# Cross maxima and self maxima in the same two PSUM banks, taking turns

## The diff under test

The units of both kinds are put into one list, in the order in which VectorE takes them, and a unit goes to bank 2 or 3 by its place in that list. TensorE waits ahead of a unit for the reduction of the unit two places before it. Bank 5 is used by the turned maxima and the projections alone, and the two waits that ordered cross units and turned maxima in it are dropped or moved to point 58.

```diff
--- before.py
+++ after.py
@@ -298,6 +298,20 @@
 
             n, a = (s + 1, p - A_FROM) if p >= A_FROM else (s, 64 - A_FROM + p)
             return (n, a) if item(n)[0] else (None, None)
+
+        MAXIMA = []
+        for s_ in SLOTS:
+            for p_ in range(POINTS):
+                n_, a_ = maxima_at(s_, p_)
+                if n_ is not None:
+                    MAXIMA.append(("a_used", 64 * n_ + a_))
+                if item(s_ - 1)[0] and p_ in XA_AT:
+                    MAXIMA.append(("xa_used", 16 * (s_ - 1) + XA_AT.index(p_)))
+        MAXIMA_AT = {unit: i for i, unit in enumerate(MAXIMA)}
+
+        def bank_a(kind, u):
+
+            return BANK_A[MAXIMA_AT[kind, u] % 2]
 
         def unit_a(a):
             return a // 16 % 2, a // 4 % 4, 4 * (a // 32) + a % 4
@@ -971,6 +985,13 @@
                     ins = mm(PS[:, BANK_B[p % 2], :], identb[:, :], MBT[:, kt, :], start=False)
                 ins.then_inc(S["b_ready"], 1)
 
+            def bank_a_free(kind, u):
+
+                at = MAXIMA_AT[kind, u]
+                if at >= 2:
+                    used, before = MAXIMA[at - 2]
+                    pe.wait_ge(S[used], before + 1)
+
             def maxima_of(n, a):
 
                 u = 64 * n + a
@@ -984,9 +1005,8 @@
                 if a == 32:
                     pe.wait_ge(S["q_high"], 224 * (n + 1))
                     pe.wait_ge(S["k_high"], 192 * (n + 1))
-                if u >= 2:
-                    pe.wait_ge(S["a_used"], u - 1)
-                mm(PS[:, BANK_A[a % 2], :], QZs[n % 2][i][:, j, P * t:P * t + P], KSs[n % 2][:, j, :]).then_inc(
+                bank_a_free("a_used", u)
+                mm(PS[:, bank_a("a_used", u), :], QZs[n % 2][i][:, j, P * t:P * t + P], KSs[n % 2][:, j, :]).then_inc(
                     S["a_ready"], 1)
 
             def values_of(n, grp, part):
@@ -1038,13 +1058,10 @@
                     pe.wait_ge(S["xk_in"], 64 * (n + 1))
                     pe.wait_ge(S["x_in0"], 96 * (n + 1))
                     pe.wait_ge(S["x_in"], 96 * (n + 1))
-                if u:
-                    pe.wait_ge(S["xa_used"], 16 * n + u)
-                if XA_AT[u] > M_TURN[0] and XA_AT[u - 1] < M_TURN[0] and item(n + 2)[0]:
-                    pe.wait_ge(S["a_mT"], 2 * (n + 2) + 1)
+                bank_a_free("xa_used", 16 * n + u)
                 for jj in range(2):
                     j = 2 * quarter + jj
-                    ins = mm(PS[:, BANK_1, 2 * NC * jj:2 * NC * jj + 2 * NC], QX[:, j, P * t:P * t + P],
+                    ins = mm(PS[:, bank_a("xa_used", 16 * n + u), 2 * NC * jj:2 * NC * jj + 2 * NC], QX[:, j, P * t:P * t + P],
                              KCZ[:, j, :, :].rearrange("p i n -> p (i n)"))
                 ins.then_inc(S["xa_ready"], 1)
 
@@ -1275,8 +1292,6 @@
                     if n is not None:
                         maxima_of(n, a)
                     if item(s + 1)[0] and p == M_TURN[0]:
-                        if l1:
-                            pe.wait_ge(S["xa_used"], 16 * n1 + sum(x < p for x in XA_AT))
                         if s + 1:
                             pe.wait_ge(S["a_mT"], 2 * (s + 1))
                         parts_turned(m3h[:, 0], BANK_1, S["a_m"], 2 * (s + 1), S["a_mTps"], 24)
@@ -1322,6 +1337,8 @@
                         if p in XA_AT:
                             cross_maxima(n1, XA_AT.index(p))
                         if p == XM_TURN:
+                            if item(s + 1)[0]:
+                                pe.wait_ge(S["a_mT"], 2 * (s + 1) + 1)
                             parts_turned(m3x, BANK_1, S["xa_m"], n1, S["xa_mTps"])
                     if l2:
                         quad, k = divmod(p, 5)
@@ -1561,10 +1578,10 @@
 
                     if 64 * n + a >= 2:
                         dve.wait_ge(S["a_used"], 64 * n + a - 1)
-                    v.tensor_tensor_reduce(biased[:, a % 2, :], PS[:, BANK_A[a % 2], :], MB[:, t, :], 1.0, TAKEN, ALU.add, ALU.max,
+                    v.tensor_tensor_reduce(biased[:, a % 2, :], PS[:, bank_a("a_used", 64 * n + a), :], MB[:, t, :], 1.0, TAKEN, ALU.add, ALU.max,
                                            mneg[:, t, 2 * j + i:2 * j + i + 1]).then_inc(S["a_used"], 1)
                     return
-                v.tensor_reduce(mneg[:, t, 2 * j + i:2 * j + i + 1], PS[:, BANK_A[a % 2], :], AX.X, ALU.max,
+                v.tensor_reduce(mneg[:, t, 2 * j + i:2 * j + i + 1], PS[:, bank_a("a_used", 64 * n + a), :], AX.X, ALU.max,
                                 negate=True).then_inc(S["a_used"], 1)
 
             def over_sums(chain, bank, half, k, ON_, rec_):
@@ -1716,7 +1733,8 @@
                             t, quarter = u // 4, u % 4
                             dve.wait_ge(S["xa_ready"], 16 * n1 + u + 1)
                             v.tensor_reduce(mnegx[:, t, 4 * quarter:4 * quarter + 4],
-                                            PS[:, BANK_1, 0:4 * NC].rearrange("p (j n) -> p j n", n=NC), AX.X,
+                                            PS[:, bank_a("xa_used", 16 * n1 + u), 0:4 * NC].rearrange(
+                                                "p (j n) -> p j n", n=NC), AX.X,
                                             ALU.max, negate=True).then_inc(S["xa_used"], 1)
                         if p == XA_AT[15] + 1:
                             dve.wait_ge(S["xa_used"], 16 * n1 + 16)
```

## The computation

```python
s = jnp.einsum('bqhd,bkhd->bhqk', q, k) * scale          # self: 512 x 512 for each head
s = jnp.where(mask, s, jnp.finfo(s.dtype).min)           # layer 1 only
a = jax.nn.softmax(s, axis=-1)
...
sc = jnp.einsum('bqhd,bkhd->bhqk', qc, kc) * scale       # cross: 512 x 77 for each head
ac = jax.nn.softmax(sc, axis=-1)
```

## The kernel as it stood

| | |
|---|---|
| time, median of 3 runs | 1866.88 us (1864.38 to 1871.68) |
| profiled execution, its own time | 1873.56 us |
| profiled execution, its span | 1871.5 us |
| TensorE matmuls busy | 1421.5 us, 76% |
| VectorE busy | 1132.1 us, 60% |
| ScalarE busy | 928.6 us, 50% |
| self maxima of layers 2 and 3 (L1567) | 512 reductions, 687 ns each |
| self maxima of layer 1 with the mask (L1564) | 256 operations, 689 ns each |
| cross maxima (L1718) | 192 reductions, 473 ns each |

### One profiled run, no edit

How to read it: one execution, slowest core, us unless ns; L and a number is a source line. 1 busy time by engine, 2 the same in 40 slices (tenths; PEclk the granted TensorE clock), 3 DMA queues, 4 the chain that set the end, 5 groups by cost and what they waited for, 6 DMA issues and landing times.

```text
span 1871.5 us, 29505 instructions
## 1 busy us (share of the span) xinstructions
PE 1421.5 (76%) x10550; PEld 624.8 (33%) x10550; DVE 1132.1 (60%) x4006; ACT 928.6 (50%) x1711; POOL 503.6 (27%) x642
## 2 busy tenths in 40 slices
PE   4125567676664479999999989999999898998745
PEld 3113445453231123333333333333333333333212
DVE  2422768695662587776757676777677767662221
ACT  0002445363551025646666766666666666676422
POOL 2011333232244530523231423233232323201100
PEclk9655565657766579999999999999999999999766
DMA  5123221201000110202020202121111212101010
GB/s 194 41 34 41 29 38 23 32 3 18 1 1 22 36 37 3 57 17 43 12 46 6 53 12 49 19 40 26 34 33 27 37 23 38 22 8 28 11 19 6
DMA packets 62306, 56.93 MB, mean 30 GB/s; under 512 B 25147, under 2 KB 57883, under 8 KB 61720
## 3 DMA queue, kind: packets, MB, share of 16 engines
q1 hardware_dynamic: 49488, 40.82, 11.5%
q0 software_dynamic: 12672, 14.23, 4.2%
HBM read 9.10 MB, written 1.05 MB: 5 GB/s over the span
## 4 chain that ended last, share of the span: by engine, by line
PE 40%; DVE 9%; issue 8%; ACT 6%; POOL 4%; DMA 3%; SPq 1%; POOLq 0%; DVEq 0%
PE PS L913 36%; PE PS L954 4%; DMA room<-room 3%; DVE minus_max L1567 3%; ACT hidden L703 2%; POOL room L648 2%; DVE cross_minus_max L1718 1%; DVE out_normed L1547 1%; ACT probs L696 1%; DVE ctx_keys_stacked L1564 1%; ACT x_normed L684 1%; POOL x_normed L582 1%; POOL room L586 1%; ACT h_channels L684 1%; DVE stats L1535 1%
## 5 line engine op out<-in xcount | busy, mean ns | idle before, releaser
L696 ACT ACTIVATE probs<-PS 128x512 f32<-128x512 f32 x768 | 450.1, 595 | 334.1 <-PE PS L913 328.2
L1567 DVE TENSOR_REDUCE minus_max<-PS 128x1 f32<-128x512 f32 x512 | 347.1, 687 | 202.3 <-PE PS L913 200.1
L913 PE MATMUL PS<-room 128*128 128x512 bf16 (+1 forms) x776 | 286.2, 383 | 5.3 <-DVE minus_max L1567 4.0
L913 PE MATMUL PS<-probs,values 128*32 128x256 f32 (+1 forms) x4096 | 278.2, 373 | 2.6 <-ACT probs L753 2.5
L500 POOL TENSOR_TENSOR rstd<-ve,minus_half 128x4 f32<-128x4 f32 x48 | 49.2, 1026 | 815.5 <-DVE ve L1542 815.0
L1564 DVE CUSTOM_DVE_ANT_0 ctx_keys_stacked<-PS,self_bias 128x512 bf16<-128x512 f32 x256 | 172.2, 689 | 87.6 <-PE PS L913 85.1
L703 ACT ACTIVATE hidden<-PS 77x512 f32<-77x512 f32 x192 | 114.0, 594 | 79.1 <-PE PS L913 78.5
L913 PEld LDWEIGHTS PS<-probs,values 128*32 128x32 f32 (+1 forms) x4096 | 88.4, 123 | 151.1 <-issue 94.7
L913 PE MATMUL PS<-k_stacked,q_stacked 48*64 48x64 bf16 (+1 forms) x704 | 92.5, 287 | 55.2 <-DMA k_stacked<-qk_parts 24.5
L913 PE MATMUL PS<-ctx_keys_stacked,room 128*128 128x154 bf16 (+1 forms) x640 | 74.1, 240 | 66.8 <-DVE cross_minus_max L1718 31.9
L1718 DVE TENSOR_REDUCE cross_minus_max<-PS 128x4 f32<-128x308 f32 x192 | 90.8, 473 | 45.0 <-PE PS L913 41.9
(11 more groups left out here) (211 smaller groups left out, 2380.8 us busy)
## 6 DMA issues: line engine op xcount, KB each, us to landing
k_stacked<-qk_parts POOLq DMA_DIRECT2D x144, 32.0 KB, 3.2
room<-qk_parts SPq DMA_DIRECT2D x144, 32.0 KB
room<-qk_parts POOLq DMA_DIRECT2D x144, 32.0 KB, 3.4
room<-room SPq DMA_DIRECT2D x72, 64.0 KB
room<-room POOLq DMA_DIRECT2D x72, 64.0 KB, 4.7
weights<-in_wpack SPq DMA_DIRECT2D x1, 4480.0 KB
q_stacked<-qk_parts SPq DMA_DIRECT2D x48, 64.0 KB
k_stacked<-qk_parts SPq DMA_DIRECT2D x48, 64.0 KB
```

What stands on the lines that cost most here:

```text
L696: a_.activation(GP[:, 4 * (grp % 2) + p % 4, :], PS[:, BANK_B[p % 2], :], ACT.Exp).then_inc(S["b_exp"], 1)
L913: return t_.matmul(o, a, m, start=start, stop=stop, **kw)
L1567: v.tensor_reduce(mneg[:, t, 2 * j + i:2 * j + i + 1], PS[:, BANK_A[a % 2], :], AX.X, ALU.max, negate=True).then_inc(S["a_used"], 1)
```

## Forecast, written ahead of the run

The prediction took VectorE as the limit in the later half of points 35 to 55. It added 10 us for ten slots and subtracted 3 us for the turn: 1866.9 + 10 - 3 = 1874 us, range 1861 to 1888 us.

## Measured

Slower: a run takes 0.73% more time than it did.

The changed kernel takes 1882.28 us (median of 9 runs, 1876.43 to 1888.01), the kernel before 1868.58 us (median of 9 runs): a ratio of 1.0073, with a 95% interval of 1.0060 to 1.0087. The change makes the kernel slower by 13.7 us. Its profiled execution took 1885.96 us, with a span of 1884.1 us.

The account below looks back on a forecast made before the run.

Parts of the forecast that it names:

- Where VectorE is the limit: Later half of points 35 to 55: VectorE, busy 13.51 of 14.30 us, would idle 0.2 to 0.3 us per close pair.
- The size per slot: In ten slots with both kinds of units: about five close pairs each, estimated at 1.0 us a slot.
- this queue: At odd points, products with the values would wait behind the late self matmul; included in the 1.0 us a slot.
- The gain at the turn: At point 47 the half maxima's turn no longer waits for the last cross reduction: at most 7.7 us, 3 us counted.
- a cross unit still waits for the cross unit before it: Where both kinds alternate, each has one bank, so TensorE's stops ahead of cross matmuls stay; no separate size given.
- the side that was forecast: Whole kernel: slower, 1874 us from 1866.9 us; slower by over 0.5% had chance 0.40, faster by over 0.5% 0.10.
- the likeliest case, within 0.5%: Whole kernel: time within 0.5% of the kernel before, chance 0.50.

## Looking back

### Why the prediction was right in direction and short in size

**The cause.** The kernel runs in slots of 64 points. In ten of them, the full slots, TensorE makes at 16 of the points 35 to 55 a self unit (128 queries by 512 keys) and a cross unit, and VectorE reduces first the one and then the other to row maxima; in the last two slots there are cross units alone. The change slows the kernel because a self matmul now waits for the self reduction of the point before it, wherever cross units stand between the self units: two kinds that alternate over two banks have one bank each. Put alone into the kernel before, with all its banks kept, that wait made it 1893.9 us against 1868.8, a ratio of 1.0145. Nine full slots took 845.9 us with it against 826.0, with equally many falls of TensorE's clock (three), and 845.3 us with the change. The change is only 13.7 us slower on the whole because the last two slots took 9.0 us less.

**Where VectorE is the limit.** The prediction said that VectorE bounds the later half of the points 35 to 55, and that it would idle for the round trip of release, matmul and next reduction, 0.2 to 0.3 us at each pair of points that follow closely. That is what the trace shows, at slightly less: self reductions that followed cross ones after 0.39 us follow after 0.57 us, 0.18 us later.

**The size per slot.** This is the step that failed most: 1.0 us a slot, 10 us in all. From point 35 to its end a slot lost 1.4 to 2.1 us where TensorE's clock fell in both kernels or in neither (0.4 us at point 41, 0.3 at 43, 1.2 from point 50 on). At the odd points 41, 53 and 55 the loss is 0.4 us, and the 0.18 us of a pair is only half of that. There the products with the values, 0.64 us, stand in TensorE's queue between the self matmul and the cross matmul. Before, they ran while TensorE would have waited anyway; now they start when that wait is over, and the cross reduction behind comes 0.81 us after the self one instead of 0.60. The prediction named this queue, but gave it no price of its own. With the products put ahead of the self matmul at points 41, 51, 53 and 55, the 0.81 us of point 53 became 0.61 us, and the changed kernel took 1876.7 us, 0.52% above the kernel before instead of 0.73%. The same order in the kernel before made it 1872.0 us, 0.31% above, so with that order in both the change costs 4.7 us instead of 13.7, and in nine full slots 13.2 instead of 19.3.

**The gain at the turn.** Minus 3 us were set down for the self maxima turned at point 47, which no longer wait for a cross reduction, out of 7.7 us for which weight loads had waited. That row was misread: 4.3 of the 7.7 us belong to point 47, and 3.4 us to another turn, that of the cross maxima at point 58, where loads still wait with the change (2.3 us). And TensorE itself had not idled ahead of the turned matmuls of point 47 in the full slots of the kernel before, but for 0.04 us in one of them, so there was nothing to win: from the cross unit of point 45 to that of point 49 the slot before and the slot after took the same time to 0.02 us. The gain is nil.

**What was not seen.** The prediction said that a cross unit still waits for the cross unit before it. That holds only where self units stand between them. In the last two slots there are none, and the cross units have two banks: six reductions in 2.63 us instead of one in 1.01 us. Given to the kernel before, in those two slots alone, two banks made it 1858.95 us, a ratio of 0.9939, and the two slots 5.3 us shorter. The other 3.7 us of the change's 9.0 are not shown to be the banks'; the granted clock of these slots was 0.88 with the change, 0.86 before and 0.85 with the two banks there alone. So the sum was plus 10 and minus 3 where the trace shows plus 19.3 in nine full slots and minus 9.0 in the last two.

**Range and chances.** The time lay in the range and on the side that was forecast; the likeliest case, within 0.5%, was not the one that came, since the loss of the full slots was about twice its term. That the time stayed within 1861 to 1888 us was in part luck: without the 9.0 us of the last two slots, which the prediction had not foreseen, it would have been about 1891 us, an estimate from the traces.

**What stays open.** In the profiled execution of the change the granted clock fell to 1.2 GHz for 3.4 us in six of the ten full slots, against three before; a slot that had such a fall where the one before had none lost 1.3 us more, at points 36 and 37. Three more of them make about 4 us of the loss, some 2.6 of it (two falls) within the 19.3 us of the nine slots. Whether the change brings them is not shown: with the new wait alone there were four, and with the cross units of the last two slots alone changed four as well. Nor is it shown how the rest of the loss divides between the round trip and the products behind the waiting matmul, as the order of the products need not cost the same in both kernels.

### What to carry to other kernels

Count the buffers of each kind of unit in the consumer's order: where two kinds alternate, two shared banks are one bank each, and the producer may run ahead by two units in place of three. A tighter wait costs more than its round trip when other work stands behind it in the same in-order queue, so look at what the queue did during the old wait. And read every stage for itself: where both kinds ran, nine slots with the two shared banks took 19.3 us more, and where only one kind did, two slots took 9.0 us less (5.3 us with the banks changed there alone).

### What the runs showed of the hardware

TensorE's clock fell at the same instructions in some slots and not in others. Windows of the kernel before and of the changed kernel at point 35, where TensorE had idled ahead of its first cross matmul (1.37 us for the copies of the cross queries before, 1.32 us with the change, where the profile names a self reduction as the releaser):

```profile
1348.90:1352.30 3.40, 3.40 (x20) 1.60 (x19) 1.92 (x4) 1.38 (x3) 0.00 (x0) 0.52 0.02 5
```

```profile
1179.00:1182.20 3.20, 3.20 (x19) 1.48 (x19) 1.85 (x4) 1.80 (x3) 0.00 (x0) 0.54 0.02 5
```

The granted clock was 0.52 and 0.54 of full speed there, so nearly all at 1.2 GHz, and 128x512 matmuls took 0.63 us instead of 0.38. In another slot of the kernel before's execution TensorE idled 1.25 us at the same point, and the clock stayed at 1.00 behind it. The Trainium skill, TensorE: Matmul & The Clock Gate, section "A second HAM failure mode: psum-queue depth-cycling", tells of a kernel whose short idles between matmul groups, as it cycles through PSUM banks, make the clock swing between its two levels. Here the fall stood behind one idle of 1.3 to 1.4 us, and across the waits of points 45 to 55 of one slot of the changed kernel, the five longest 0.43 to 0.95 us, the clock was 1.00.

The order of two independent pieces of work in TensorE's queue was worth as much as the change itself: the products with the values ahead of the self matmuls at the odd points, with every bank and wait as before, cost 0.79% (0.53% to 1.06%). A part of this can be the clock's: in its profiled execution the clock fell in eight of the ten full slots, against three without that order.
